# Two transformer layers on one core: next phase's weights fetched and split in the running phase's drain, shift added by VectorE

### Which function is being tuned?

```python
mod = silu(c) @ w_mod + b_mod                       # 128 x 6*288
sh_msa, sc_msa, g_msa, sh_mlp, sc_mlp, g_mlp = split(mod, 6)
xn = ln(x) * (1 + sc_msa[:, None]) + sh_msa[:, None]
q, k, v = split_heads(xn @ w_qkv + b_qkv)           # 16 heads of 18
o = softmax(q @ k.T * 18 ** -0.5) @ v
x = x + g_msa[:, None] * (o @ w_proj + b_proj)
xn2 = ln(x) * (1 + sc_mlp[:, None]) + sh_mlp[:, None]
h = gelu(xn2 @ w1 + b1)                             # 288 -> 1152
x = x + g_mlp[:, None] * (h @ w2 + b2)              # 1152 -> 288
```

### What was edited?

The three separate weights stages (MLP of layer 0, attention of layer 1, MLP of layer 1) are gone. The split weights of attention and of the MLP each have fixed SBUF tensors for the whole program, and the raw float32 weights are fetched into the space of the low parts, which are then made in place. SyncE issues the fetches near the end of the running phase; ScalarE and VectorE make the high and low parts in the last steps of its pipeline (steps T to T + 5 of attention, m = 1 to 8 of the group step behind the last of the MLP). The first attention keeps its rows per sequence. Everywhere else x * scale + shift is made by six tensor_scalar operations of 64 columns on VectorE in place of one multiplication over 384, the bias is two rows (high and low) of the "rest" weights, and no rows go through DRAM. Smaller parts: the copies of the last 32 channels on GpSimd in the prologue are dropped, o and the MLP's gate have one buffer in place of two, the MLP's preparation stands at m = 0, 2, 4, 6 in place of 1, 3, 5, 7, the factor 18 ** -0.5 of layer 1 moves to the exponential, and semaphores are cleared once per layer in place of once per stage.

```diff
+    def split(self, name, shape):
+
+        at = -(-self.nc.sbuf_base // 32) * 32
+        made = self.sb(name, shape, F32R)
+        return made, self.nc.alloc_sbuf_tensor_at(self.prefix + name + "_raw", shape, F32, offset=at)
...
-    act.activation(xn[:, 0:2 * P].unsqueeze(1), x[:, ds(t, 1), 0:2 * P], ACT.Identity, bias=nb, scale=rs)
-    return act.activation(xn[:, 2 * P:3 * P].rearrange("p (a r) -> p a r", a=4), x[:, ds(t, 1), 2 * P:C].broadcast_to([P, 4, REST]),
-                          ACT.Identity, bias=nb, scale=rs)
+    return act.activation(xn[:, :].unsqueeze(1), res["x"][:, ds(t, 1), :], ACT.Identity, bias=res["nb"][:, ds(t, 1)], scale=res["rs"][:, ds(t, 1)])
+
+
+def modulate(dve, dst, src, scale, shift, t):
+
+    for c in range(3):
+        n = P if c < 2 else REST
+        for b in range(SEQS):
+            cols, seq = slice(b * L, (b + 1) * L), ds(SEQS * t + b, 1)
+            last = dve.tensor_scalar(dst[0:n, c, cols], src[0:n, c * P + b * L:c * P + (b + 1) * L],
+                                     scale[0:n, c, seq], shift[0:n, c, seq], ALU.mult, ALU.add)
+    return last
...
-        for l in range(2):
-            pool.wait_ge(w_in[l], 64)
-            for j, (part, _) in enumerate(ADAPT):
-                for n, c in ((P, slice(0, 2)), (REST + 1, slice(2, 3))):
-                    src = wm[l][0:n, c, part * C + 2 * P:(part + 1) * C]
-                    last = pool.tensor_copy(wm_rest[l][0:n, c, j, :].rearrange("p c (a r) -> p c a r", a=4),
-                                            src.unsqueeze(2).broadcast_to([n, src.shape[1], 4, REST]))
-            last.then_inc(dup_done, 1)
...
+def attention_tensors(k):
+
+    made = {"rest": [k.sb(f"wqkv_rest{u}", [P, 2 * QKVH], F32R) for u in range(2)], "o_rest": k.sb("wo_rest", [P, C], F32R), "gains": k.sb("gains", [P, 1])}
+    made["hi"], made["rest_raw"] = k.split("wqkv_hi", [P, 2, 2 * QKVH])
+    made["lo"], made["raw"] = k.split("wqkv_lo", [P, 2, 2 * QKVH])
+    made["o_hi"], made["o_rest_raw"] = k.split("wo_hi", [P, 2, C])
+    made["o_lo"], made["o_raw"] = k.split("wo_lo", [P, 2, C])
+    return made
+
+
+def mlp_tensors(k):
+
+    made = {"rest": k.sb("w1_rest", [P, FF], F32R)}
+    made["hi"], made["rest_raw"] = k.split("w1_hi", [P, 2, FF])
+    made["lo"], made["raw"] = k.split("w1_lo", [P, 2, FF])
+    made["hi2"] = k.sb("w2_hi", [P, MT, C], F32R)
+    made["lo2"], made["raw2"] = k.split("w2_lo", [P, MT, C])
+    return made
+
+
+def prologue(nc, w, res, dram, aw, sems, rows_out):
     with ExitStack() as ctx:
-        k = Kit(nc, ctx, f"att{l}_")
-        wqkv_hi, wqkv_lo = k.sb("wqkv_hi", [P, 2, 2 * QKVH], F32R), k.sb("wqkv_lo", [P, 2, 2 * QKVH], F32R)
-        wqkv_rest = [k.sb(f"wqkv_rest{u}", [P, 2 * QKVH], F32R) for u in range(2)]
-        wo_hi, wo_lo, wo_rest = k.sb("wo_hi", [P, 2, C], F32R), k.sb("wo_lo", [P, 2, C], F32R), k.sb("wo_rest", [P, C], F32R)
-        gains = k.sb("gains", [P, 1])
-
-        rows = k.sb("rows_hi", [P, 2, QKVH], F32R), k.sb("rows_lo", [P, 2, QKVH], F32R), k.sem("rows_out")
-        with ExitStack() as temporary:
-            k = Kit(nc, temporary, f"aw{l}_")
-            with nc.Block() as block:
-
-                modulated = modulation(w, res, dram, k.renamed("mod_"), block) if l == 0 else None
-                attention_weights(w, res, dram, k, block, l, wqkv_hi, wqkv_lo, wqkv_rest, wo_hi, wo_lo, wo_rest, gains, rows, modulated)
-        attention_tiles(nc, res, dram, l, wqkv_hi, wqkv_lo, wqkv_rest, wo_hi, wo_lo, wo_rest, gains, rows[2])
-
-
-def attention_weights(w, res, dram, k, block, l, wqkv_hi, wqkv_lo, wqkv_rest, wo_hi, wo_lo, wo_rest, gains, rows, modulated):
-
-
-
+        k = Kit(nc, ctx, "first_", sems)
+        rows = k.sb("rows_hi", [P, 2, QKVH], F32R), k.sb("rows_lo", [P, 2, QKVH], F32R), rows_out
+        first = dict(res)
+        first[f"adapt0{SHIFT_MSA}"] = k.sb(f"adapt0{SHIFT_MSA}", [P, 3, P])
+        with nc.Block() as block:
+
+            modulated = modulation(w, first, dram, k.renamed("mod_"), block)
+            attention_weights(w, first, dram, k, block, aw, rows, modulated)
...
+def low_bias(dve, dst, raw, pick):
+
+    return dve.scalar_tensor_tensor(dst, dst, pick, raw, ALU.mult, ALU.add)
...
+                if normed:
+                    sp.wait_ge(rows_out, 32)
+
+                def next_weights(i):
+
+                    w1, w2 = w[f"fc1_w{l}"], w[f"fc2_w{l}"].rearrange("(m p) n -> p m n", p=P)
+                    if i == LOADS:
+                        sp.dma_start(raw_rest, w1[2 * P:C, :]).then_inc(rest_in, 16)
+                        sp.dma_start(raw_bias, w[f"fc1_b{l}"].broadcast_to([2, FF])).then_inc(rest_in, 16)
+                    if i in (LOADS, LOADS + 1):
+                        c = i - LOADS
+                        sp.dma_start(mw["raw"][:, c, :], w1[c * P:(c + 1) * P, :]).then_inc(w1_in[c], 16)
+                    if i in (LOADS + 2, LOADS + 3, LOADS + 4):
+                        c = i - LOADS - 2
+                        sp.dma_start(mw["raw2"][:, PARTS[c], :], w2[:, PARTS[c], :]).then_inc(w2_in[c], 16)
...
-                    if within(t, T):
+                    if normed and within(t, T):
...
+                    if not normed:
+                        modulate(dve, xs, tp[:, XT_BANK, :], scale, shift, t).then_inc(s["xs"], 1)
+                        return
...
+                def next_weights(i):
+
+
+                    if i == SPLITS + 1:
+                        dve.wait_ge(rest_hi, 1)
+                        dve.tensor_tensor(mw["rest"][2 * REST:BIAS, :], raw_rest, mw["rest"][0:REST, :], ALU.subtract)
+                        dve.wait_ge(bias_hi, 1)
+                        low_bias(dve, mw["rest"][BIAS:BIAS + 2, :], raw_bias, res["hot"][BIAS:BIAS + 2, PICK:PICK + 1]).then_inc(rest_lo, 1)
+                    if i in (SPLITS + 2, SPLITS + 3):
+                        c = i - SPLITS - 2
+                        dve.wait_ge(w1_hi_done, c + 1)
+                        dve.tensor_tensor(mw["lo"][:, c, :], mw["raw"][:, c, :], mw["hi"][:, c, :], ALU.subtract)
+                    if i in (SPLITS + 3, SPLITS + 4, SPLITS + 5):
+                        c = i - SPLITS - 3
+                        dve.wait_ge(w2_hi_done, c + 1)
+                        dve.tensor_tensor(mw["lo2"][:, PARTS[c], :], mw["raw2"][:, PARTS[c], :], mw["hi2"][:, PARTS[c], :], ALU.subtract)
...
+                def next_weights(i):
+
+
+                    if i == SPLITS:
+                        act.wait_ge(rest_in, 32)
+                        act.activation(mw["rest"][0:REST, :], raw_rest, ACT.Copy).then_inc(rest_hi, 1)
+                        act.activation(mw["rest"][REST:2 * REST, :], raw_rest, ACT.Copy)
+                        act.activation(mw["rest"][BIAS:BIAS + 2, :], raw_bias, ACT.Copy).then_inc(bias_hi, 1)
+                    if i in (SPLITS + 1, SPLITS + 2):
+                        c = i - SPLITS - 1
+                        act.wait_ge(w1_in[c], 16)
+                        act.wait_ge(rest_lo, 1)
+                        act.activation(mw["hi"][:, c, :], mw["raw"][:, c, :], ACT.Copy).then_inc(w1_hi_done, 1)
+                    if i in (SPLITS + 2, SPLITS + 3, SPLITS + 4):
+                        c = i - SPLITS - 2
+                        act.wait_ge(w2_in[c], 16)
+                        act.activation(mw["hi2"][:, PARTS[c], :], mw["raw2"][:, PARTS[c], :], ACT.Copy).then_inc(w2_hi_done, 1)
...
-def mlp(nc, w, res, dram, out, l):
-    with ExitStack() as ctx:
-        k = Kit(nc, ctx, f"mlp{l}_")
-        w1 = k.sb("w1_hi", [P, 2, FF], F32R), k.sb("w1_lo", [P, 2, FF], F32R), [k.sb(f"w1_rest{u}", [P, FF], F32R) for u in range(2)]
-        w2 = k.sb("w2_hi", [P, MT, C], F32R), k.sb("w2_lo", [P, MT, C], F32R)
-        b2 = k.sb("b2", [P, C])
-        rows = k.sb("rows_hi", [P, FF], F32R), k.sb("rows_lo", [P, FF], F32R), k.sem("rows_out")
-        mlp_weights(nc, w, res, dram, l, w1, w2, b2, rows)
-        mlp_groups(nc, res, dram, out, l, w1, w2, b2, rows[2])
...
-        PREP = (1, 3, 5, 7)
-        STAT = (2, 4, 6, 8)
+        PREP = (0, 2, 4, 6)
+        STAT = (1, 3, 5, 7)
...
+                def next_weights():
+
+                    wq, wo = w["qkv_w1"], w["o_w1"]
+                    two_parts(raw_rest, wq[2 * P:C, :], rest_in)
+                    two_parts(raw_bias, w["qkv_b1"].broadcast_to([2, 3 * C]), rest_in)
+                    for c in range(2):
+                        two_parts(aw["raw"][:, c, :], wq[c * P:(c + 1) * P, :], wqkv_in[c])
+                    sp.dma_start(raw_orest, wo[2 * P:C, :]).then_inc(orest_in, 16)
+                    sp.dma_start(raw_obias, w["o_b1"].broadcast_to([2, C])).then_inc(orest_in, 16)
+                    sp.dma_start(aw["o_raw"][:, :, :], wo[0:2 * P, :].rearrange("(c p) n -> p c n", c=2)).then_inc(wo_in, 16)
+
+                sp.dma_start(b2[:, :], w[f"fc2_b{l}"].broadcast_to([P, C])).then_inc(b2_in, 16)
 
                 def emit(i, u):
-                    if within(i, NG):
```

(159 more changed lines are left out.)

233 lines of the change are left out of this document (80 added, 153 removed).

### What did one profiled run look like?

How to read it: one execution, slowest core, us unless ns; L and a number is a source line. 1 busy time by engine, 2 the same in 40 slices (tenths; PEclk the granted TensorE clock), 3 DMA queues, 4 the chain that set the end, 5 groups by cost and what they waited for, 6 DMA issues and landing times. The chain is left out here.

```text
span 2338.1 us, 69198 instructions
## 1 busy us (share of the span) xinstructions
PE 2207.9 (94%) x23879; PEld 1978.6 (85%) x23879; DVE 1510.3 (65%) x3435; ACT 1322.9 (57%) x3112; POOL 940.3 (40%) x1973
## 2 busy tenths in 40 slices
PE   8699999999969999999977999999998799999998
PEld 5589999999958988888866999999997599999997
DVE  6268888888854666666654666666666455555554
ACT  1388888888843333333326888888885533333331
POOL 3157777777732433444331333333332223323222
PEclk9799999999979999999988999999999799999999
DMA  7000000000021010000000000000000311111110
GB/s 263 22 16 20 19 17 19 19 19 19 19 84 33 23 24 13 22 23 23 21 24 26 21 17 19 19 19 19 18 18 20 93 42 44 43 43 39 37 43 31
DMA packets 66266, 79.28 MB, mean 34 GB/s; under 512 B 7578, under 2 KB 62950, under 8 KB 66172
## 3 DMA queue, kind: packets, MB, share of 16 engines
q1 hardware_dynamic: 65596, 77.45, 11.5%
q10 hardware_dynamic: 576, 0.59, 0.1%
HBM read 63.86 MB, written 14.16 MB: 33 GB/s over the span
## 5 line engine op out<-in xcount | busy, mean ns | idle before, releaser
L1222 DVE CAST mg_h_hi<-mg_hid 128x512 fp32r<-128x512 f32 x288 | 143.3, 498 | 385.2 <-ACT mg_hid L1262 384.4
L1288 PE MATMUL mg_yp<-mlp_w_hi,mg_h_hi 128*128 128x288 f32 x1152 | 340.3, 295 | 0.0
L1289 PE MATMUL mg_yp<-mlp_w_lo,mg_h_hi 128*128 128x288 f32 x1152 | 340.1, 295 | 0.0
L1290 PE MATMUL mg_yp<-mlp_w_hi,mg_h_lo 128*128 128x288 f32 x1152 | 339.6, 295 | 0.0
L1169 POOL TENSOR_TENSOR mg_x_lo<-mg_xs,mg_x_hi 128x256 fp32r<-128x256 f32 x128 | 94.5, 738 | 516.4 <-ACT mg_x_rest L1249 516.4
L1262 ACT ACTIVATE mg_hid<-mg_hp 128x512 f32<-128x512 f32 x288 | 164.3, 589 | 230.2 <-PE mg_hp L1279 229.7
L1248 ACT ACTIVATE mg_x_hi<-mg_xs 128x256 fp32r<-128x256 f32 x128 | 53.5, 418 | 416.1 <-DVE mg_xs L1203 415.6
L1224 DVE TENSOR_TENSOR mg_h_lo<-mg_hid,mg_h_hi 128x512 fp32r<-128x512 f32 x288 | 232.6, 808 | 9.9
L1277 PE MATMUL mg_hp<-mg_x_hi,mlp_w_hi 128*128 128x512 f32 x576 | 229.8, 399 | 0.0
L1279 PE MATMUL mg_hp<-mg_x_hi,mlp_w_lo 128*128 128x512 f32 x576 | 228.8, 397 | 0.0
L1278 PE MATMUL mg_hp<-mg_x_lo,mlp_w_hi 128*128 128x512 f32 x576 | 228.5, 397 | 0.0
(11 more groups left out here) (175 smaller groups left out, 5854.4 us busy)
## 6 DMA issues: line engine op xcount, KB each, us to landing
at_gate<-gate SPq DMA_DIRECT2D x256, 72.0 KB, 2.6
mg_gate<-gate SPq DMA_DIRECT2D x64, 288.0 KB, 4.3
x<-in_x SPq DMA_DIRECT2D x8, 1152.0 KB, 13.4
out_x<-x SPq DMA_DIRECT2D x16, 576.0 KB, 3.1
att_wqkv_rest<-qkv_rows SPq DMA_DIRECT2D x256, 6.8 KB
mod_wm<-in_mod_w SPq DMA_DIRECT2D x4, 864.0 KB
mw_raw<-in_fc_w SPq DMA_DIRECT2D x6, 432.0 KB, 7.7
mw_raw<-in_fc_w SPq DMA_DIRECT2D x4, 576.0 KB, 5.2
```

Of the source, the lines that this page charges most:

```text
L1288: pe.matmul(dst, h_hi[:, r, cols], w2_hi[:, m, :], start=(m == 0), stop=False)
L1289: pe.matmul(dst, h_hi[:, r, cols], w2_lo[:, m, :], start=False, stop=False)
L1290: last = pe.matmul(dst, h_lo[:, r, cols], w2_hi[:, m, :], start=False, stop=(m == MT - 1))
```

### What were the times without the change?

| | before |
|---|---|
| median of 3 runs | 2341.72 us (2340.71 to 2344.79) |
| the profiled execution | 2339.88 us, span 2338.1 us |
| TensorE matmul / VectorE / ScalarE / GpSimd busy | 94% / 65% / 57% / 40% |
| TensorE in 40 slices of 58 us, tenths busy | 8699999999969999999977999999998799999998 |
| VectorE in the same slices | 6268888888854666666654666666666455555554 |
| granted TensorE clock, tenths | 9799999999979999999988999999999799999999 |

### What did the forecast say?

TensorE bounds the steady phases; between phases, where the change acts, chains through the other engines feed it. The terms sum as -47 - 5 + 10 + 8 + 3 = -31, so 2311 us, range 2292 to 2328.

### Did it help?

Run time went up by 1.9%.

The changed kernel takes 2386.36 us (median of 4 runs, 2381.42 to 2393.07) against 2341.22 us before: 1.92% slower, ratio 1.0192 with a 95% interval of 1.0164 to 1.0219. The profiled execution has a span of 2379.6 us against 2338.1; its mean granted TensorE clock is 0.970 of full speed, against 0.967.

The account below looks back on a forecast made before the run.

Parts of the forecast that it names:

- strongest way to the other side: Rival: 0.65 us per tile not hidden in the order of waits; half of 125 us exposed gives 2373 us; slower 0.04.
- The six operations take about 1.2 us, 0.65 more than the one.: Shift on VectorE: six 128x64 operations replace one of 549 ns, priced from the smallest tensor_scalar, 0.14 us; 0.65 us more per tile.
- In steady state VectorE has room for 0.65; I allow 3 us.: Steady phases: VectorE has room for the shift's extra 0.65 us per tile; 3 us allowed in all.
- The weights stages go: 47 us.: Gaps between phases: removing the three weights stages saves 15.7, 15 and a third like the first, 47 us in all.
- The fills of MLP and attention lengthen by 8 us.: Phase fills: 2.6 us per MLP fill, 0.65 in attention's, plus 1 us each for the ones rows; 8 us lost.
- The prologue and the clock give 5 us.: Prologue without GpSimd copies, no wait for rows per sequence, and a clock that falls for shorter times: 5 us saved.
- The drains of attention lengthen by 10 us.: Attention's drains: splits on VectorE and ScalarE, some 8 us on each engine, lengthen each drain 5 us, 10 in all.
- MLP's drain is long on TensorE and hides its share.: MLP's drain: long on TensorE, so it hides its share of the weight splits; no loss counted.

### Why was the prediction wrong?

The forecast was 2311 us, faster by 31; measured were 2386.4, slower by 45. **The main cause is the shift added by six small operations on VectorE: it costs 93 us.** With one multiplication in their place, and all else of the change kept (the shift left out of the result), the kernel took 2293.3 us, at the same granted clock (0.968 against 0.970). The spans of the two profiled executions differ by 90 us. The six operations put alone into the kernel before made it 74 us slower (2412.7 against 2338.2), in a form even shorter than the change's. The prediction named this as its strongest way to the other side, at 2373 us, and gave slower 4 chances in 100.

The change in three measured steps: the MLP's preparation at even steps, alone, 2338.2 to 2326.2 us (-12); the weights' homes, their splits in the drains and the rest of the change without the six operations, to 2293.3 (-33); the six operations, to 2386.4 (+93). The last time is from the first measurement, where the kernel before took 2341.2 us and not 2338.2, so the steps add up to 48 and not 45.

Point by point:

- **"The six operations take about 1.2 us, 0.65 more than the one."** They took 1.59 us, 1.03 more. The price had been guessed from a tensor_scalar of one column, 0.14 us. Six operations with a constant as second operand took 1.24 us, and each started 193 ns behind the other ((1.24 - 0.274) / 5, 274 ns being one); with two operands read per row they start 252 ns apart ((1.59 - 0.332) / 5). The Trainium skill's page "VectorE: DVE Perf Modes", section "The TRN2 errata", states for a read from PSUM 120 cycles plus the number of elements over the perf-mode factor, at 0.96 GHz. With a factor of one, as an estimate, 64 columns are 192 ns and 384 are 525. The runs agree for the constant operand (193 ns) and are 5% above it for the one multiplication (0.55 us). With two operands per row they show 60 ns more than with a constant.
- **"In steady state VectorE has room for 0.65; I allow 3 us."** This is the step that failed. It cost 82 us in steady state: 44.8 us in MLP 0, 21.1 in MLP 1 and 15.7 in attention 1, each between first and last update, with and without the six operations. Room there was: with 1.16 us of other work per MLP tile on VectorE, placed behind the signal that the tile is ready, the kernel took 2294.6 us against 2293.3 without, while VectorE was busier (218 of 300 us) than in the changed kernel (201 of 300). What counted is that the time stood ahead of the signal. How it gets from there to TensorE is read from the waits. ScalarE has the copy of the tile in front of the next step's GELU, so a late tile delays the GELU, then the split of h and the update on VectorE, then TensorE in front of the second product (34.6 us of idle time where it had none). In MLP 0 it also delays GpSimd's low rest of x, and TensorE in front of the first product (14.1 us). In attention 1 TensorE waits 12.1 us for VectorE's low rest of o, a wait that is not there with one multiplication. The idle time explains 49 of the 66 us of the MLPs. Shares of busy time said nothing of this; it had to be read from what ScalarE waits for (up to 4.9 us for the tile already before) and what stands behind that wait.
- **"The weights stages go: 47 us."** The mechanism was right and the size nearly so. The three gaps of 17.7, 17.3 and 18.0 us became 0.5, 1.6 and 0.5. From the last update of one phase to the first of the next, 34.5 us were gained in three transitions, the longer fills of the MLP already in it. With one multiplication the three transitions took 43.1 us less than before.
- **"The fills of MLP and attention lengthen by 8 us."** The total was right, the parts were not. The way to the first update of each MLP is 4.4 and 4.2 us longer with the six operations than with one multiplication, about four tiles at 1.03 us, and that of attention 1 is the same.
- **"The prologue and the clock give 5 us."** The way to the first update fell by 7.7 us, but this stretch varies from profile to profile: 145.0 to 149.3 us in three profiled kernels with the old prologue, 141.2 to 146.4 in five with the new one. So about 3 us, not clear of the scatter.
- **"The drains of attention lengthen by 10 us."** They lengthened by 13 and 9, so 22. The sum of the splits' durations missed that ScalarE and VectorE wait for each other across them: ScalarE stood 5.37 us for VectorE's low parts, and TensorE stood behind ScalarE. With all splits moved into the last step the drains were back at 40.7 and 35.2 us, as before the change; the total stayed at 2384.0 us, since the splits then stood behind the drain.
- **"MLP's drain is long on TensorE and hides its share."** Right. With one multiplication, MLP 0, whose last step now also splits the next attention's weights, took 447.8 us from first to last update, and MLP 1, which splits nothing, 447.8 too.
- **Not weighed at all: the preparation at even steps.** It is worth 12 us in the kernel before, where it removes 8.4 us of TensorE waiting for GpSimd in MLP 0, and 102 us in the changed one: with the preparation back at odd steps, the changed kernel took 2488.4 us. At odd steps the operations stand behind the eight of the update at m = 1, and TensorE waits 85.2 us for GpSimd's low rest of x, made from the tile. The granted clock fell to 0.948, which is in the 102 us too.

What stays open: the same 1.03 us per tile, 66 us per phase, cost 44.8 us in MLP 0, 21.1 in MLP 1 and 15.7 in attention 1. The waits differ by phase as told, but no run changed one of them alone. And 17 us of what the MLPs lose do not show as idle time of TensorE.

### What carries over to other kernels?

VectorE was idle 35% of the time and still had nothing to spare at one point: before work is added to an engine, look who waits for the result and what the waiting engine has queued behind that wait. Here 1.03 us ahead of the signal cost a quarter to two thirds of its length per tile, depending on the phase; 1.16 us behind the signal, where VectorE was about to wait for a GELU, was free. And price small operations by a row of the same operand kinds and shape, since six pieces of 64 columns took almost three times the one piece of 384.

### What did the hardware show besides?

The four multiplications of the update by the gate, both inputs in SBUF, take 755 ns each when GpSimd adds to x at the same time, and 452 ns when it does not. The first fence is of the changed kernel in MLP 1 (1950 to 2250 us), the second of the same kernel with the preparation at odd steps, where GpSimd's addition comes later:

```profile
L1222 DVE TENSOR_TENSOR mg_upd<-mg_upd,mg_gate 128x288 f32<-128x288 f32 x36 | 25.0, 755 | 0.0
...
L1219 DVE TENSOR_TENSOR mg_upd<-mg_yp,mg_b 128x288 f32<-128x288 f32 x36 | 13.9, 448 | 0.0
```

```profile
L1222 DVE TENSOR_TENSOR mg_upd<-mg_upd,mg_gate 128x288 f32<-128x288 f32 x36 | 14.0, 452 | 0.0
```

The Trainium skill's page "SBUF — State Buffer", section "SBUF: two separate sides", states that an operation of VectorE with two SBUF inputs and one of GpSimd that reads SBUF take turns at a shared port, whole instructions at a time. The trace agrees: 303 ns more per operation when the two overlap, and none for L1219, whose first input is in PSUM (448 ns). It was not the cause here: the kernel before with even steps has the same 756 ns and is faster.

In the slowest kernel of all, the changed one with odd steps, TensorE was idle 33 of 240 us in MLP 0, and its granted clock averaged 0.94 of full speed there, a mix of its two levels (1.2 and 2.4 GHz). In the changed kernel the same window shows 19 us idle and 1.00. The window of the slowest:

```profile
900.00:1140.00 240.00, 206.90 (x1159) 180.72 (x1158) 154.21 (x444) 67.33 (x156) 78.88 (x130) 0.94 0.06 15
```

Two partitions did not make an operation cheap: the low bias, a scalar_tensor_tensor on 2x1152, took 2.00 us in the drain of layer 0, more than the 1.35 us of the subtraction on 32x1152 ahead of it. In layer 1's drain of the same kernel it took 1.42 us. GpSimd ran a 0.79 us addition to x beside the first and stood idle beside the second, which fits the pair above but was not tested.
